# Building the masked layer's matrix during the graph layer's transposition through DRAM

## The edit

The loads of the fields, the building loop on VectorE and its matmuls on TensorE move from stage G into stage F, between the copies of the transposed rows and the bias. On SyncE the field loads stand between the stores and the loads of the rows. The squares of stage F get another buffer, since their old one is overwritten by the loop's weighted rows. The clearing covers the 256 columns that are used, not all. A merge becomes two operations: `(replaced == 0) * old`, then plus the new values.

```diff
@@ squares_scalar @@
+    squares = n.squares_f if stage == "F" else n.squares
...
@@ f_sync @@
     load(m, sp, [part for rows, flat in by_heads(m) for part in two_parts(flat, rows)])
+    masked_sync(m, sp)
     load(m, sp, two_parts(m.h[0:NP, :, :], m.flat.rearrange("(p l d) -> p l d", p=NP, l=NL)))
@@ f_tensor @@
     pass_tensor(m, pe, "F", rows_of(m, pe))
+    masked_tensor(m, pe)
@@ f_vector @@
     sums_there(m, dve, "F sum")
+    masked_begin(m, dve, step)
     read_products(m, dve, "F", lambda l, k: dve.tensor_copy(row(m.h, l), m.banks[k][0:NP, 0:D]))
+    masked_vector(m, dve, step)
     n.sync.wait(dve, "F rows")
...
@@ g_vector, now masked_begin, masked_vector and g_vector @@
     n.vector.reach("G turns", dve.tensor_copy(s.turns_i[0:NP, :], s.turns[0:NP, :]))
-    norm_vector(m, dve, step, "G", m.x)
     dve.sem_inc(s.fields_free, J)
-    step(dve.memset(m.acc, 0.0))
+
+
+def masked_vector(m, dve, step):
+    n, s = m.n, m.mk
+    step(dve.memset(m.acc[:, :, 0:D], 0.0))
...
-    with step.loop(masked_turns(m, ENGINE.DVE), J * 26) as it:
+    with step.loop(masked_turns(m, ENGINE.DVE), J * 18) as it:
...
-                step(dve.tensor_tensor(old, w, bank[:, :, 0:P], ALU.mult))
-                step(dve.tensor_tensor(w, w, old, ALU.subtract))
-                dve.tensor_tensor(w, w, bank[:, :, P:2 * P], ALU.add).then_inc(s.merged, 1)
+                step(dve.scalar_tensor_tensor(old, bank[:, :, 0:P], 0.0, w, ALU.is_equal, ALU.mult))
+                dve.tensor_tensor(w, old, bank[:, :, P:2 * P], ALU.add).then_inc(s.merged, 1)
...
+def g_vector(m, dve, step):
+    n = m.n
+    norm_vector(m, dve, step, "G", m.x)
     read_products(m, dve, "G", ...)
```

More of the change, by code:

```diff
@@ L1087 @@
                                       ("D sum", 1), ("D3 ratio", 1), ("D rows", 1), ("D sources", 1), ("D terms", 1)]
-                + [("F sum", 1), ("F product", NL), ("F relu", 1), ("F rows", NL)]
-                + [("G turns", 1)] + norm_labels("G") + [("G weights", 1), ("G rows", NL)] + norm_labels("H")
+                + [("F sum", 1), ("G turns", 1), ("F product", NL), ("G weights", 1), ("F relu", 1), ("F rows", NL)]
+                + norm_labels("G") + [("G rows", NL)] + norm_labels("H")
                 + [(f"H{i} {what}", n) for i in LAYERS
@@ L1119, in place_nodes @@
     e = m.edge
+    n.squares_f = r[0:NP, 3840:3840 + NL * D].rearrange("p (l d) -> p l d", l=NL)
     n.stats = e[0:NP, 0:6 * NL].rearrange("p (l s) -> p l s", s=6)
@@ L1568, in squares_scalar @@
     n = m.n
-    each_node(act, n.scalar, lambda l, k: act.activation(row(n.squares, l), row(m.h, l), ACT.Square,
+    squares = n.squares_f if stage == "F" else n.squares
+    each_node(act, n.scalar, lambda l, k: act.activation(row(squares, l), row(m.h, l), ACT.Square,
                                                          accum_out=n.sq[:, bass.ds(l, 1)]))
@@ L2294, in masked_turns, with masked_sync @@
     return turns[0]
-def g_sync(m, sp):
+def masked_sync(m, sp):
     s = m.mk
@@ L2305, in g_sync, with masked_begin @@
                          [:, bass.ds(g, 1), :, 0:4].rearrange("p g k r -> p (g k) r")).then_inc(s.fields_in[j], 16)
-def g_vector(m, dve, step):
+def masked_begin(m, dve, step):
     n, s = m.n, m.mk
@@ L2373, in g_vector, with masked_tensor @@
     n.vector.wait(dve, "G rows")
-def g_tensor(m, pe):
+def masked_tensor(m, pe):
     s = m.mk
@@ L2398, in g_tensor @@
                 last.then_inc(s.products, 1)
+def g_tensor(m, pe):
     m.n.vector.wait(pe, "G weights")
@@ L2511, in _ @@
             f_sync(m, sp)
-            g_sync(m, sp)
             for i in LAYERS:
```

## The program it belongs to

```python
x = x + _L1_gnn_ref(h, edge_index, ...)      # stage F ends this layer ("second graph layer")
#   out = segment_sum(...)                   # (n, H, DH), taken back to rows by a plain reshape of (H, n, DH)
#   out = relu(out + b_conv); return proj(expmap0(out))
h = jnp.maximum(_layernorm(x, axis=-1), 0.0)
x = x + _L2_gnn_ref(h, edge_weight, src, dst)    # stage G ("masked layer")
#   W = jnp.zeros((d, d)).at[rows, cols].set(w_est)   # d = 256; a later edge replaces an earlier one
#   return X @ W
```

## Baseline

| what | value |
|---|---|
| median of 3 runs | 5407.18 us (5405.95 to 5412.4) |
| profiled execution: its own time, its span | 5407.09 us, 5405.2 us |
| busy share: PE, DVE, ACT, POOL | 68%, 66%, 43%, 55% |
| chain that ended last: POOL, PE, DVE, issue | 26%, 25%, 17%, 15% |
| mean granted TensorE clock | 0.72 of full speed |

### Its profile

The page is one execution under the profiler, slowest core; times in us unless marked ns, Lnnn a source line. Parts: engine busy times, 40 slices in busy tenths (PEclk is TensorE's granted clock), DMA queues, the critical chain, the costliest instruction groups (busy, mean ns, idle before and its releaser), DMA issues.

```text
span 5405.2 us, 82202 instructions
## 1 busy us (share of the span) xinstructions
PE 3649.8 (68%) x20638; PEld 3323.9 (61%) x20638; DVE 3560.5 (66%) x8189; ACT 2317.7 (43%) x5545; POOL 2978.0 (55%) x3142
## 2 busy tenths in 40 slices
PE   5798862666526565950788834578885888758887
PEld 3798761545415554740777724477874887758786
DVE  3865542777786555126688847478884788848887
ACT  3011112444324332541666620466654666456664
POOL 0177774777737773000777700177763777547773
PEclk9555556888758777985677766777776777767777
DMA  3233217777513332003666520266653666445663
GB/s 101 74 96 89 85 49 121 227 224 225 159 38 105 105 105 76 0 6 80 151 147 149 143 50 1 58 149 148 145 131 88 145 149 146 100 122 145 148 146 87
DMA packets 716945, 609.76 MB, mean 113 GB/s; under 512 B 471192, under 2 KB 611851, under 8 KB 715760
## 3 DMA queue, kind: packets, MB, share of 16 engines
q0 software_dynamic: 140800, 357.94, 24.4%
q1 hardware_dynamic: 575841, 248.42, 19.5%
HBM read 563.62 MB, written 42.34 MB: 112 GB/s over the span
## 4 chain that ended last, share of the span: by engine, by line
POOL 26%; PE 25%; DVE 17%; issue 15%; ACT 9%; DMA 3%; SPq 2%; DVEq 2%; ACTq 0%; POOLq 0%; PEldq 0%
POOL sb_rows L522 14%; PE bank_low L1994 11%; POOL sorted_edges L487 8%; DVE sb_sums L2093 5%; ACT sb_sel L1926 4%; PE bank_low L1264 3%; POOL sb_rows L1879 3%; PE bank_high L1978 2%; ACT sb_sel L1929 2%; PE bank_high L1535 2%; ACT sb_sums L1937 1%; PE bank_low L1546 1%; PE bank_high L1994 1%; POOL sb_h L1879 1%; PE bank_high L1264 1%
## 5 line engine op out<-in xcount | busy, mean ns | idle before, releaser
L1879 POOL DMA_INDIRECT sb_rows<-row_table,sb_src_i x1120 | 1058.9, 945 | 1371.9 <-DMA dst_table<-sb_w 1031.8
L1978 PE MATMUL bank_high<-sb_sums 128*128 128x4 f32 x3520 | 548.0, 282 | 246.9 <-DMA sb_sums<-dst_table 244.8
L1879 POOL DMA_INDIRECT sb_h<-row_table,sb_src_i x640 | 605.4, 946 | 195.1 <-issue 188.7
L1978 PEld LDWEIGHTS bank_high<-sb_sums 128*128 128x128 f32 x3520 | 529.4, 233 | 254.3 <-issue 230.4
L2093 DVE TENSOR_TENSOR sb_sums<-sb_sums,bank_low 128x256 f32 x1320 | 555.1, 421 | 190.5 <-PE bank_low L1994 73.5
L1994 PE MATMUL bank_low<-sb_sel,sb_rows 128*128 128x128 f32 x3360 | 600.5, 356 | 98.4 <-ACT sb_sel L1929 73.6
L1994 PEld LDWEIGHTS bank_low<-sb_sel,sb_rows 128*128 128x128 f32 x3360 | 574.2, 267 | 101.7 <-ACT sb_sel L1929 70.4
L1926 ACT ACTIVATE sb_sel<-sb_w 128x128 f32<-128x128 f32 x1760 | 555.3, 386 | 0.0
L522 POOL DMA_INDIRECT sb_rows<-v_table,sb_src_i x440 | 434.4, 987 | 213.0 <-issue 132.8
L522 POOL DMA_INDIRECT sb_rows<-k_table,sb_src_i x440 | 416.1, 946 | 193.9 <-issue 131.0
L487 POOL DMA_INDIRECT sorted_edges<-sb_sums x440 | 447.2, 1016 | 126.5 <-issue 117.2
(11 more groups left out here) (403 smaller groups left out, 7486.8 us busy)
## 6 DMA issues: line engine op xcount, KB each, us to landing
sb_sums<-q_table SPq DMA_DIRECT2D x440, 128.0 KB
sb_sums<-loc_rows SPq DMA_DIRECT2D x440, 128.0 KB
sb_rows<-in_dst_row SPq DMA_DIRECT2D x55, 512.0 KB, 3.8
sb_sums<-dst_table SPq DMA_DIRECT2D x1760, 2.0 KB
sb_edge<-run_flags SPq DMA_DIRECT2D x272, 84.0 KB
sb_rows<-row_table,sb_src_i POOLq DMA_INDIRECT x1120
sb_rows<-in_efT SPq DMA_DIRECT2D x55, 260.0 KB
row_table<-sb_h SPq DMA_DIRECT2D x4, 2843.8 KB
```

Source lines behind the costliest of these rows:

```text
L1879: pool.indirect_dma_start(out=ring_rows(m, t, 1)[:, 0, :], out_offset=None, in_=m.row_table[:, :], in_offset=bass.IndirectOffsetOnAxis(ap= ...
L1978: last = pe.matmul(f.reached[:, g * KF + k - CHUNKS[c][0], :], f.turned[:, g % 3, k, :], f.window[:, g % J, k, :], start=True, stop=True)
```

## Timing with the edit

The kernel now needs 0.83% less time.

| kernel | median | spread | ratio to before, 95% interval |
|---|---|---|---|
| before, timed again beside it | 5407.61 us | 5405.95 to 5412.4 | |
| changed | 5362.38 us | 5361.46 to 5363.85 | 0.9917 [0.9902, 0.9932] |

The kernel became 45.2 us faster. The forecast was 5368 us, with 5361 to 5376 as the range: the direction and the range hold, the range by 1.4 us at its lower end, and the gain came out 6 us larger than its sum.

A forecast was written before the change was run, and what follows sets the result against it. Bound by a serial chain through VectorE: 216 us from the copies' end becomes 21 + 109 + 45.5 = 175.5 us, 40.5 us less; 1.5 us given back, so 5407 - 39 = 5368 us, range 5361 to 5376.

The forecast's parts named there:

- The move: The matrix-building loop starts in VectorE's 37.5 us wait for rows, 21 us after the copies; the 8.5 us between disappear.
- The rest of the layer: Bias, relu, norm and residual of the second graph layer now follow the loop and take 45.5 us.
- The merge: In the matrix-building loop the subtraction goes, 18.4 us; 14.5 us come through, so the loop lasts 109 us.
- The cold pass: At the masked layer's pass, TensorE arrives after 45 us without work; 1.5 us of the gain given back.
- The way to the other side: Field packets and row read-back delay each other until about 3230, two-operation merge gains nothing: about 5418 us; slower 0.01.

## Review

### Why the prediction was right, and where its sum was off

**The main cause.** The change is 45.2 us faster (5407.61 to 5362.38 us) for two reasons, each tried alone: moving the loop that builds the matrix, with its merge left at three operations, gave 24.8 us (5383.14 us), because the loop fills a wait for the transposition; and the two-operation merge in the old place gave 17.8 us (5390.17 us). The stretch is a serial chain, so what lets the loop start sooner or makes it shorter goes into the time almost whole: a start 17.8 us later, with a loop 1.2 us shorter, cost 16.6 us.

**The move, right.** The prediction said that the loop would fill VectorE's wait of 37.5 us for the rows, but only from the landing of the fields on, and that the 8.5 us of clearing and fetching ahead of the loop would vanish. From the end of VectorE's copies of the transposed rows to the loop's first operation it allowed 21 us; the trace shows 21.3 us, 19.64 of them a wait for the first fields. When the field loads were issued behind the read-back instead, the loop started 39.1 us behind the copies and the kernel took 5378.94 us, 16.6 us more. That shows the gain of the move to be mostly overlap with the transposition: 16.6 of its 24.8 us go if the loop starts only about when the rows are back, and the other 8.2 us are close to the 8.5 us of clearing and fetching. The rest of the layer behind the loop, with the normalization, was allowed 45.5 us and took 46.1 us (3300.33 to the first activation of the pass at 3346.45; the last 0.4 us lie behind the normalization's last row, where the sum ended).

**The merge, right in kind and mis-sized.** The prediction took out the subtraction, 18.4 us, and gave back 3.9 us for longer waits for TensorE's products. Both are in the trace: the fused operation costs 424 ns, as the plain multiply did (421 ns), and the first operation of a tile idles 3.5 us more. What the sum left out is that the same loop waits for TensorE in another place too. In each group of tiles VectorE waits for the matmuls that spread the keys; that wait fell from 7.5 to 2.7 us, because the granted clock during them was 1.00 (the upper level, 2.4 GHz) in three of five groups (2.05 us) where it had been 0.50 to 0.57 in all (3.5 to 3.8 us). The loop thus took 103.7 us instead of the predicted 109.

**The cold pass, wrong.** 1.5 us were given back for a slower start, because TensorE would come to the masked layer's pass after some 45 us without work. It did (48.79 us idle), but before the change it had also idled ahead of that pass, 6.17 us behind the last products, and that was enough: the first four matmuls on the new matrix took the same 2.06 us, at a granted clock of 0.50 both times. Before:

```profile
3390.22 1.09 ACT L1315 ACTIVATE sb_rows<-sb_x,sb_edge 125x256 f32 x2 [133.03 <-DVE sb_w L2370]
...
3390.95 1.16 PE L1237 MATMUL bank_low<-sb_consts,sb_rows 125*128 125x125 f32 x4 [6.17 <-ACT sb_rows L1315]
...
3392.32 2.06 PE L1264 MATMUL bank_low<-sb_sums,sb_rows 128*125 128x256 f32 x4 [0.21 <-ACT sb_rows L1209]
```

and after:

```profile
3346.45 1.09 ACT L1316 ACTIVATE sb_rows<-sb_x,sb_edge 125x256 f32 x2 [0.98 <-DVE sb_edge L1299]
...
3347.18 1.17 PE L1238 MATMUL bank_low<-sb_consts,sb_rows 125*128 125x125 f32 x4 [48.79 <-ACT sb_rows L1316]
...
3348.55 2.06 PE L1265 MATMUL bank_low<-sb_sums,sb_rows 128*125 128x256 f32 x4 [0.20 <-ACT sb_rows L1210]
```

The sum from the copies' end was to be 175.5 us and 1.5 us for the cold pass, 177 us; the trace has 21.3 + 103.7 + 46.1 = 171.1 us. The 6 us between are the loop (5.3 us) and the cold pass (1.5 us), less 0.9 us by which the start and the rest of the layer were set too short. From the copies' end to the same first activation it was 216.5 us before (3173.76 to 3390.22): the 45.3 us between account for the whole measured gain of 45.2 us.

**The way to the other side** was that fields and rows would hold each other up until about 3230 and that a comparison on a PSUM operand would be as slow as two operations. Neither came: the fields landed 2.2 us after their issue, and the comparison costs nothing extra.

**What stays open.** What sets the moment at which the clock falls. Before, TensorE idled 5.25 to 5.55 us between a group's last product and the next group's key matmuls, and the clock fell 2.3 to 5.2 us behind that product, always ahead of the keys; after, it idled 2.6 to 2.8 us, and the clock fell ahead of the keys in one group of four. The fast keys do not come from the new place: with the move alone no group's keys took less than 3.5 us, and with the merge alone two groups had 2.05 us. Nor do they come from the short idle time by itself: extra TensorE matmuls, which nobody reads, that cut it to 2.3 to 3.2 us under a three-operation merge left the keys at 2.83 to 3.78 us, and there the clock fell 2.6 to 3.4 us behind the last of them, in three of four groups while the keys ran. With extra matmuls in both idle stretches of a group the loop's mean clock rose to 0.87 and the loop fell from 124.2 to 118.7 us, and yet four of five groups had slow keys.

### What to carry to other kernels

When a chain waits for a transfer, look for work that does not depend on it, and ask what that work's own inputs wait for: here 21 of the 37.5 us stay lost because the fields are loaded behind the stores, and putting them behind the read-back too cost 16.6 us more. Loading them ahead of the stores was not tried. An operation taken out of a loop that alternates between two engines is worth its own time less the new waits for the other engine; look for every place of the loop where that engine is waited for, since its clock may change with the loop's rhythm. An allowance for a cold start belongs in the sum only if the start was warm before.

### What was not expected of the hardware

A `(a == 0) * b` with `a` in PSUM over 128x256 numbers takes 424 ns, as a multiply or an add of the same shape does (421 and 422 ns). TensorE's clock answers to a change of VectorE's program alone: the mean granted clock of the loop was 0.72 with three operations in a merge, in either place, and with two 0.76 in the old place and 0.80 in the new one. Five small field loads that land 2.2 us after their issue behind the stores took up to 11.6 us when they were issued behind the loads of all the rows (3125 x 256 numbers of 4 bytes, 3.2 MB). The Trainium skill, "DMA: Bandwidth & Descriptors", section "Two DMAs through the same engine are not ordered", says that descriptors of one queue of an engine start in order. The run agrees as far as the fields came 39.1 us behind the copies, where the rows came after 37.5 us in the kernel before.
